# Adaptive-norm transformer block with a top-2 mixture of experts: router scores with tokens on the partitions, reordered routing steps, eight record buffers, and a sum made by accumulating transfers

**Trace summary.** How to read it: one execution, slowest core, us unless ns; L and a number is a source line. 1 busy time by engine, 2 the same in 40 slices (tenths; PEclk the granted TensorE clock), 3 DMA queues, 4 the chain that set the end, 5 groups by cost and what they waited for, 6 DMA issues and landing times. The chain is left out here.

```text
span 1142.2 us, 26897 instructions
## 1 busy us (share of the span) xinstructions
PE 993.3 (87%) x6583; PEld 895.8 (78%) x6583; DVE 887.8 (78%) x2559; ACT 816.7 (72%) x2060; POOL 552.0 (48%) x841
## 2 busy tenths in 40 slices
PE   4449999999999999999999999999898467778870
PEld 4349999999999999999999999999544167767870
DVE  5738989898989898989898989898766445556655
ACT  2438888888888888888888888888645147656750
POOL 4224444444444445444544454445307737657674
PEclk9769999999999999999999999999989769989995
DMA  7274545454545454545455545543411286675636
GB/s 172 76 100 116 152 145 137 110 168 129 133 133 146 135 133 133 143 138 152 115 138 161 133 115 151 149 130 83 141 35 43 70 253 176 191 250 166 203 95 220
DMA packets 123269, 159.01 MB, mean 139 GB/s; under 512 B 21547, under 2 KB 76726, under 8 KB 123224
## 3 DMA queue, kind: packets, MB, share of 16 engines
q1 hardware_dynamic: 115416, 147.92, 46.8%
q0 software_dynamic: 4544, 8.47, 2.2%
q10 hardware_dynamic: 3264, 2.10, 0.7%
HBM read 48.89 MB, written 39.67 MB: 78 GB/s over the span
## 5 line engine op out<-in xcount | busy, mean ns | idle before, releaser
L627 POOL TENSOR_SCALAR probs<-probs,inv_sum 128x512 f32<-128x512 f32 (+3 forms) x512 | 268.0, 537 | 408.9 <-DVE inv_sum L750 408.9
L707 ACT ACTIVATE probs<-probs,neg_max 128x512 f32<-128x512 f32 (+3 forms) x512 | 285.2, 567 | 18.6 <-DVE neg_max L765 16.9
L765 DVE CUSTOM_DVE_ANT_0 probs<-ps_scores,mask 128x512 f32<-128x512 f32 (+3 forms) x512 | 238.2, 484 | 27.7 <-issue 13.5
L746 DVE TENSOR_TENSOR pt_lo<-ps_probsT,pt_hi 128x896 fp32r<-128x896 f32 (+1 forms) x256 | 207.8, 823 | 63.4 <-ACT pt_hi L686 59.9
L686 ACT ACTIVATE pt_hi<-ps_probsT 128x896 fp32r<-128x896 f32 (+1 forms) x256 | 166.7, 703 | 107.0 <-PE ps_probsT L861 107.0
L838 PE MATMUL ps_scores<-k_twice,q_both 128*128 128x256 f32 (+2 forms) x512 | 163.6, 330 | 15.3 <-issue 13.5
L92 PE MATMUL ps_out<-pt_hi,v_hi 128*128 128x256 f32 (+2 forms) x512 | 167.2, 327 | 2.3 <-DVE pt_lo L746 2.2
L93 PE MATMUL ps_out<-pt_lo,v_hi 128*128 128x256 f32 (+2 forms) x512 | 166.5, 325 | 0.0
L94 PE MATMUL ps_out<-pt_hi,v_lo 128*128 128x256 f32 (+2 forms) x512 | 166.5, 325 | 0.0
L861 PE MATMUL ps_probsT<-ident,probs 128*128 128x128 f32 x1280 | 160.8, 272 | 0.5 <-POOL probs L627 0.5
L839 PE MATMUL ps_scores<-k_pad,q_both 128*128 128x256 f32 (+2 forms) x512 | 161.2, 325 | 0.0
(11 more groups left out here) (203 smaller groups left out, 2249.5 us busy)
## 6 DMA issues: line engine op xcount, KB each, us to landing
k_twice<-k_hi SPq DMA_DIRECT2D x256, 128.0 KB, 2.3
hT<-split_weights SPq DMA_DIRECT2D x39, 512.0 KB, 3.8
slots<-empty_records SPq DMA_DIRECT2D x32, 520.0 KB, 3.2
w_in<-aw SPq DMA_DIRECT2D x64, 256.0 KB, 2.7
k_pad<-k_lo SPq DMA_DIRECT2D x128, 128.0 KB, 2.4
split_weights<-weight_split SPq DMA_DIRECT2D x32, 256.0 KB, 2.5
tile_in<-slots SPq DMA_DIRECT2D x39, 130.0 KB, 3.2
h_in<-hT SPq DMA_DIRECT2D x8, 512.0 KB, 2.9
```

The source lines that it names most:

```text
L627: nc.gpsimd.tensor_scalar(probs[u][:, at], probs[u][:, at], inv_sum[:, u, k:k + 1], 1.0, ALU.mult, ALU.mult).then_inc(normed, 1)
L707: nc.scalar.activation(probs[u][:, s_cols(qt)], probs[u][:, s_cols(qt)], ACT.Exp, bias=neg_max[:, u, k:k + 1], scale=-1.0, accum_out=row_s ...
L746: nc.vector.tensor_tensor(pt_lo[:, a:b], ps_pt[:, a:b], f32(pt_hi[:, a:b]), ALU.subtract).then_inc(pt_lo_done, 1)
L765: nc.vector.tensor_tensor_reduce(probs[u][:, s_cols(qt)], ps_s[k % 2][:, 0:WIDTH[qt]], mask[:, S - WIDTH[qt]:S], -SM_SCALE, HUGE, ALU.add, ...
```

**Old kernel.**

- time, median of 3 runs: 1143.24 us (1141.36 to 1144.5)
- the profiled execution: 1143.93 us, span 1142.2 us
- PE busy: 993.3 us (87% of the span)
- DVE busy: 887.8 us (78%)
- ACT busy: 816.7 us (72%)
- POOL busy: 552.0 us (48%)

**Task.**

```python
x = L0_attn_x                                    # (8, 512, 128)
mod = (_silu(L0_c) @ L0_wmod).reshape(L0_c.shape[0], 6, 1, -1)
sa, ca, ga, sb, cb, gb = (mod[:, 0], mod[:, 1], mod[:, 2], mod[:, 3], mod[:, 4], mod[:, 5])
ga = (2 * (ga >= 0) - 1) * jnp.maximum(jnp.abs(ga), 0.25)
gb = (2 * (gb >= 0) - 1) * jnp.maximum(jnp.abs(gb), 0.25)
h = _layernorm(x, axis=-1) * (1 + ca) + sa
x = x + ga * attention(h, W_K, W_Q, W_V, W_O)
h = _layernorm(x, axis=-1) * (1 + cb) + sb
# the experts, over all T = 4096 tokens:
score = jax.nn.relu(xf @ rw1 + rb1) @ rw2 + rb2  # (T, 8)
_, topi = jax.lax.top_k(score, 2)
mask = jnp.zeros(score.shape, bool).at[jnp.arange(T)[:, None], topi].set(True)
gate = jax.nn.softmax(jnp.where(mask, score, -jnp.inf), axis=-1)
for e in range(8):
    y = jax.nn.relu(xf @ W1[e] + b1[e]) @ W2[e] + b2[e]
    out = out + gate[:, e:e + 1] * y
x = x + gb * out
```

**Change tried.**

- The table of biases in memory goes. The biases are loaded once, broadcast, into on-chip memory, GpSimd copies the first layer's beside them, and each tile's bias buffer is filled from there. The table of gates is turned on TensorE in the first stage and stored from rows, not element by element in attention.
- The router's second layer has the hidden values as the stationary operand and gives scores with tokens on the partitions; the bias is added on the way out of PSUM, and the turning of the scores through TensorE goes.
- The steps of routing are reordered on all engines: slots are found a step earlier, 16 of the 64 scatters are issued between the steps (4, 6, 6) where 8 were, and 24 of the first 40 are left for after the last norm where 32 were.
- Records and biases have eight buffers in place of six.
- The rows are stored in eight transfers behind tiles 1 to 8, not one behind tile 2, and read back in eight behind tiles 14 to 21, not one behind tile 19.
- At the end only the first choice's answers are read plainly. GpSimd's queue reads the second choice's and adds them in the transfer; GpSimd's eight additions go.

```diff
@@ -102,7 +102,6 @@
...
-                bias_rows=nc.dram_tensor("bias_rows", (E, P, BIASES), F32, kind="Internal").ap(),
...
@@ -118,7 +117,7 @@
...
-            rw2=sb("rw2_sb", [P, FT, E]), rb1=sb("rb1_sb", [P, FT]), rb2=sb("rb2_sb", [E, 1]),
+            rw2=sb("rw2_sb", [P, FT, E]), rb1=sb("rb1_sb", [P, FT]), rb2=sb("rb2_sb", [P, E]),
...
@@ -231,7 +230,7 @@
...
-        sign, size = sb("gate_sign", [P, 2, B]), sb("gate_size", [P, 2, B])
+        sign, size, gates = sb("gate_sign", [P, 2, B]), sb("gate_size", [P, 2, B]), sb("gates", [B, D])
...
-                sp.dma_start(keep["rb2"][:], dram["rb2"].rearrange("(e a) -> e a", a=1)).then_inc(r_loaded, 16)
+                sp.dma_start(keep["rb2"][:], dram["rb2"].unsqueeze(0).to_broadcast([P, E])).then_inc(r_loaded, 16)
...
@@ -279,8 +279,11 @@
...
+            sp.wait_ge(gates_ready, 1)
+            sp.dma_start(dram["gate_rows"], gates[:]).then_inc(gates_stored, 16)
             sp.wait_ge(r_loaded, 5 * 16)
...
         @block.gpsimd
@@ -373,6 +376,8 @@
                         ln_rows(nc, vec, keep, ln, LN_GROUP_OF[b], b)
                 vec.wait_ge(weights_hi, n + 1)
...
+            vec.wait_ge(gates_turned, 1)
+            nc.vector.tensor_copy(gates[:], bank[3][0:B, 0:D]).then_inc(gates_ready, 1)
...
@@ -409,7 +414,9 @@
...
                 last.then_inc(weights_done, 1)
-            pe.wait_ge(weights_lo, 3)
+            pe.wait_ge(weights_lo, 4)
+            pe.wait_ge(mod_step, 5)
+            nc.tensor.transpose(bank[3][0:B, 0:D], mod[:, GATE_B, :], ident[:]).then_inc(gates_turned, 1)
             for b in range(B):
                 ln_turn(nc, pe, keep, ln, b, bank[0:3])
 
...
@@ -587,11 +594,6 @@
...
-            with nc.allow_non_contiguous_dma("tables of biases and gates"):
-                sp.dma_start(dram["bias_rows"][:, :, 0:D], dram["b2"].unsqueeze(1).to_broadcast([E, P, D])).then_inc(tables, 16)
-                sp.dma_start(dram["bias_rows"][:, :, D:BIASES].rearrange("e p k -> p e k"), keep["b1"][:]).then_inc(tables, 16)
-                sp.dma_start(dram["gate_rows"].rearrange("b d -> d b"), keep["mod"][:, GATE_B, :]).then_inc(tables, 16)
-
...
@@ -915,7 +916,7 @@
...
-        IN, W1S, OUT = 6, 4, 4
+        IN, W1S, OUT = 8, 4, 4
...
+        biases = sb("biases", [P, E, BIASES])
...
+        PER_STEP = [4, 6, 6]
...
+            sp.dma_start(biases[:, :, 0:D], dram["b2"].unsqueeze(0).to_broadcast([P, E, D])).then_inc(bias_loaded, 16)
             for i in range(N):
                 if i == 0:
                     sp.wait_ge(hidden, W1S * FT)
                     sp.wait_ge(table_ready, 2)
+                    sp.wait_ge(bias_loaded, 16)
+                    sp.wait_ge(b1_copied, 1)
...
@@ -1030,24 +1036,23 @@
...
-                sp.dma_start(bias_in[i % IN][:], dram["bias_rows"][bass.ds(e, 1), :, :].rearrange("a p n -> p (a n)")).then_inc(tile_in[i % IN], 16)
+                sp.dma_start(bias_in[i % IN][:], biases[:, bass.ds(e, 1), :].rearrange("p a n -> p (a n)")).then_inc(tile_in[i % IN], 16)
...
-                if i == 2:
-                    sp.wait_ge(ln["rows"], B)
-                    sp.dma_start(dram["rows"].rearrange("(n p) d -> p n d", p=P), x[:]).then_inc(rows_stored, 16)
-                if i == FULL_TILES + IN:
-                    sp.wait_ge(rows_stored, 16)
-                    sp.dma_start(x[:].rearrange("p (b t) d -> p b (t d)", t=NT),
-                                 dram["rows"].rearrange("(b p t) d -> p b (t d)", p=P, t=NT)).then_inc(rows_loaded, 16)
+                if 1 <= i <= B:
+                    b = i - 1
+                    sp.wait_ge(ln["rows"], b + 1)
+                    sp.dma_start(dram["rows"][b * S:(b + 1) * S, :].rearrange("(t p) d -> p t d", p=P), x[:, tiles_of(b), :]).then_inc(rows_stored, 16)
+                if FULL_TILES < i <= FULL_TILES + B:
+                    b = i - FULL_TILES - 1
+                    sp.wait_ge(rows_stored, B * 16)
+                    sp.dma_start(x[:, tiles_of(b), :].rearrange("p t d -> p (t d)"),
+                                 dram["rows"][b * S:(b + 1) * S, :].rearrange("(p t) d -> p (t d)", p=P)).then_inc(rows_loaded, 16)
...
             for b in range(B):
-                for k in range(CHOICES):
-                    at = k * TOKENS + b * S
-                    to = acc[:, b, :] if k == 0 else f32(hT[:, b, 0, :])
-                    sp.dma_start(to, dram["answers"][at:at + S, :].rearrange("(p t) d -> p (t d)", t=NT)).then_inc(back[b], 16)
...
@@ -1055,18 +1060,20 @@
...
         def _(pool):
-            def scatter(b, t, k):
-                tile = b * NT + t
-                nc.gpsimd.indirect_dma_start(out=dram["slots"], out_offset=bass.IndirectOffsetOnAxis(ap=slot[:, k, tile:tile + 1], axis=0),
-                                             in_=records[:, k, tile, :], in_offset=None).then_inc(scattered[b >= EARLY], 16)
-
-            def scatter_sequence(b):
-                g = [hi > b for lo, hi in PICKS].index(True)
-                pool.wait_ge(slots_ready, g + 1)
-                pool.wait_ge(rows_copied, CHOICES * (b + 1))
-                for t in range(NT):
-                    for k in range(CHOICES):
-                        scatter(b, t, k)
+            todo = [(b, t, k) for b in range(B) for t in range(NT) for k in range(CHOICES)]
+            waited = []
+
+            def scatters(n):
+                for b, t, k in todo[:n]:
+                    g = [hi > b for lo, hi in PICKS].index(True)
+                    if b not in waited:
+                        pool.wait_ge(slots_ready, g + 1)
+                        pool.wait_ge(rows_copied, CHOICES * (b + 1))
+                        waited.append(b)
+                    tile = b * NT + t
+                    nc.gpsimd.indirect_dma_start(out=dram["slots"], out_offset=bass.IndirectOffsetOnAxis(ap=slot[:, k, tile:tile + 1], axis=0),
+                                                 in_=records[:, k, tile, :], in_offset=None).then_inc(scattered[b >= EARLY], 16)
+                del todo[:n]
 
             for e in range(E):
                 nc.gpsimd.memset(rank[:, e:e + 1], float(E - e)).then_inc(consts, 1)
@@ -1087,17 +1094,16 @@
                 nc.gpsimd.iota(steps[:], pattern=[[TILE, steps_of]], base=base, channel_multiplier=0,
                                allow_small_or_imprecise_dtypes=True).then_inc(consts, 1)
             for b in range(LAG, B):
-                if b == B - 1:
-                    scatter_sequence(0)
+                if b > LAG + 2:
+                    scatters(PER_STEP[b - LAG - 3])
                 ln_rstd(nc, pool, keep, ln, b, tiles_of(b))
                 if b == LAG:
                     for k in range(CHOICES):
                         nc.gpsimd.iota(records[:, k, :, AT_ROW:AT_ROW + 1].bitcast(I32), pattern=[[S, B], [P, NT]],
                                        base=k * TOKENS, channel_multiplier=1)
-            for b in range(1, EARLY):
-                scatter_sequence(b)
-            late = [(b, t, k) for b in range(EARLY, B) for t in range(NT) for k in range(CHOICES)]
-            ready = 0
+                    pool.wait_ge(bias_loaded, 16)
+                    nc.gpsimd.tensor_copy(biases[:, :, D:BIASES], keep["b1"][:]).then_inc(b1_copied, 1)
+            scatters(CHOICES * EARLY * NT - sum(PER_STEP))
             for i in range(1, N + 3):
                 m = i - 1
                 if m < N and m >= FULL_TILES:
@@ -1113,18 +1119,11 @@
...
-                        pool.wait_ge(slots_ready, g + 1)
-                        pool.wait_ge(rows_copied, CHOICES * PICKS[g][1])
-                        ready = g + 1
-                    scatter(b, t, k)
-                late = late[take:]
+                scatters(4 if i < 3 else 2)
             for b in range(B):
-                pool.wait_ge(back[b], CHOICES * 16)
-                nc.gpsimd.tensor_tensor(acc[:, b, :], acc[:, b, :], f32(hT[:, b, 0, :]), ALU.add).then_inc(both, 1)
+                pool.wait_ge(first_back[b], 16)
+                nc.gpsimd.dma_start(acc[:, b, :], dram["answers"][TOKENS + b * S:TOKENS + (b + 1) * S, :].rearrange("(p t) d -> p (t d)", t=NT),
+                                    accum_op=ALU.add).then_inc(back[b], 16)
 
         @block.scalar
         def _(act):
@@ -1139,25 +1138,24 @@
                 n = group_size(g)
                 nc.scalar.activation(gap_exp[g % 2][:, 0:n], gap[g % 2][:, 0:n], ACT.Exp).then_inc(exp_ready, 1)
 
-            for s in range(LAG, B + LAG + 2):
+            for s in range(LAG, B + LAG + 1):
                 b = s - LAG
                 if b < B:
                     copy_rows(b)
-                if s + 1 < B:
-                    gate_acc(nc, act, keep, 0, s + 1, (s + 1) % 2)
-                if b < B:
                     for f in range(FT):
                         act.wait_ge(hidden, b * FT + (f + 1))
                         wait(act, scored, b - 1)
                         nc.scalar.activation(relu[b % 2][:, f, :], ps_h[f][:], ACT.Relu,
```

(114 more changed lines are left out.)

**Forecast.** Attention was taken as bound by TensorE and the engines around it, with gains where they stand still: 13 - 1 + 10 + 20 + 3 = 45 us, so 1143 - 45 = 1098 us, range 1080 to 1119 us.

**After the run.** Faster: a run takes 4.0% less time than it did.

The changed kernel takes 1095.86 us (median of 4 runs, 1094.93 to 1101.45) against 1142.3 us for the kernel before (4 runs, 1141.02 to 1144.5): a ratio of 0.960 with an interval of 0.957 to 0.964. The forecast was 1098 us, range 1080 to 1119. The profiled executions, 1143.93 us before and 1096.37 us after, have spans of 1142.2 and 1094.6 us.

What follows compares the result with a forecast made beforehand.

Steps and rivals of the forecast that it cites:

- The standstill at the start of attention: Near attention's start all engines idle at least 10 us; without the element-wise tables, taken as the cause, 13 us come back.
- the 1 us set aside for turning the gates in preparation: In preparation, before attention: turning the gates was to cost about 1 us, subtracted from the gains.
- Routing: GpSimd's scatters set the tiles' start; with 24 left of 32 at 1.28 us each, the last comes 10 us earlier.
- an even trade against shorter steps: In routing, shorter steps may give 1 us more; extra scatters between the steps may hold a norm back by as much.
- The tiles: TensorE waits 30.9 us for records; two more buffers and row transfers in pieces remove about two thirds, 20 us.
- The other suspect: In the tiles, row transfers in pieces, credited together with two more buffers for 20 us, with no separate size.
- The tail: GpSimd's additions slow VectorE's products; sixteen alone need 11 us, but the accumulating transfer follows the plain one: 3 us gain.
- The way to a slower kernel: Accumulating transfers cost some 30 us in the tail, TensorE's stall stays in attention, tiles bound elsewhere: 1150 us; slower 0.03.

**Why the prediction was right, and what its parts were worth.**

The forecast was 1098 us, the sum of four separate gains, and 1095.86 us was measured. The main cause of the outcome is two of the four: eight record buffers in place of six, and the three stores of tables that are gone from the start of attention, above all one of 4 KB in 4-byte pieces. With six buffers put back alone the kernel took 1121.34 us, 25.5 us more; with the three stores of tables put back alone it took 1112.02 us, 16.2 us more. Taken as adding up, that is 41.7 us of the 46.4 between the medians. That the total came within 2.2 us is in part luck: the forecast was too low by 9.0 us in attention and the tiles and too high by 6.2 us in routing and the tail, and these errors cancelled.

**The standstill at the start of attention: forecast 13 us less 1 us in preparation, measured 15.5 us.** The reason was right in the main. Before, every engine was idle for over 10 us around 70 to 80 us while the transfer engines were over 90% busy. The step took the element-wise tables as the cause because they were the only transfers there that do not recur. That was not so: the 512 KB broadcast of the second layer's biases in the same turn does not recur either, and it had a share. With the store of the gates alone put back (1024 elements of 4 bytes) the kernel took 1107.08 us in a single run, 11.2 us more, and attention ended 9.3 us later in the trace; with the biases' pieces of 16 bytes as well 1107.85 us and 8.3 us; with the broadcast of 512 KB in pieces of 512 bytes too, 1112.02 us and 14.7 us. So 4 KB cost 9 to 11 us, and the 128 times larger broadcast 4 to 6 us more. The term was a little small. TensorE's own wait there was 13.5 us, and its granted clock was at its lower level (0.50) when work resumed, from 80 to 85 us, so idle time was not the whole price. And the 1 us set aside for turning the gates in preparation did not appear: attention's first product starts at 48.52 us, before the change at 48.71 us. The Trainium skill says on its page "DMA: Bandwidth & Descriptors", in the section "Specifications", that a transfer wants pieces of at least 512 B for its full rate, and that smaller ones are read, modified and written. For the 4-byte pieces the runs agree on the low rate, and none shows the reading and rewriting. The pieces of 16 bytes, equally below that size and as many, added nothing that could be seen beside the gates' store; without it they were not run, so no run here shows their price by themselves.

**Routing: forecast 10 us, measured 6.1 us; this is the term that was mis-sized.** Eight fewer scatters stand behind the last norm, and they do cost what was said: 24 run from 860.13 to 889.63 us, 1.28 us each. But measured from attention's end the last norm came 4.2 us later than before (79.5 us against 75.3). The forecast had put such a delay down to scatters between the steps, as an even trade against shorter steps. It was something else in the diff: GpSimd waits, between the first and the second norm of routing, for the broadcast of biases, which is queued behind 4.5 MB of weights and gates. That wait is 13.21 us long, and VectorE's next norm stood 6.6 us for it. With that copy moved two norms later, the last norm and the first tile came 4.5 us earlier in the trace; the median, 1093.58 us, is too near to show it by itself. The last norm then stands 74.7 us behind attention's end, so the shorter steps and the scatters between them did come out about even, as forecast. The router's new second layer and the new order of the steps were not put back alone, so their separate worth is not shown.

**The tiles: forecast 20 us, measured 25.5 us.** The reason was right and the size a bit low. Before, TensorE waited 30.9 us for records between 940 and 1112 us, in 20 waits. In both kernels a tile's record load may go out only when the answers of the tile that last used its buffer have landed. In the kernel before, with six buffers, the last load went out at 1095.61 us and TensorE took the tile up at 1099.05, 3.4 us later, as long as a load takes to land (median 3.3 us). With eight, it went out at 1045.40 and was used at 1052.17 us, 6.8 us later. The pace over the last 25 tiles went from 4.54 to 3.67 us. The forecast turned the waits themselves into a gain and took two thirds of them. More came back than the waits shown: behind the fourteenth tile TensorE's waits for records fell by 18.4 us (from 18.8 to 0.4) and the 25 tiles by 21.9 us, and with six buffers put back alone 20.2 us of waits cost 25.0 us. A likely reason is that every wait also held up the engines behind, as GpSimd's waits for the rectified values fell from 27.6 us to 4.8 us between the fourteenth tile and the end; no run tests it by itself. Only 3.5 us of the gain lies ahead of the fourteenth tile (68.8 us from the first to it before, 65.3 after), since that tile waits for 24 scatters, most of which GpSimd issues two to a tile, in its turn: TensorE stands 13.58 us there now, where it stood 2.96 us. The other suspect, the rows in eight transfers and not in one, is worth some 4 us: with one transfer each way put back alone the kernel took 1100.99 us, 5.1 us more by the medians, with the tiles 4.0 us longer in the trace, and intervals that overlap.

**The tail: forecast 3 us, measured 0.7 us.** Half of the step held. Without GpSimd's additions VectorE's 16 operations ran at 0.69 us each, where they had taken up to 1.75 us beside them, so its part fell from 18.1 to 11.9 us (1120.81 to 1138.9, and 1079.78 to 1091.7). The Trainium skill, page "GPSIMD Engine Reference", section "1. Specifications", has GpSimd share its interfaces to on-chip memory with VectorE, with contention where VectorE's instruction has two inputs there. The two durations agree. But VectorE began 13.0 us behind the last scatter of answers, before only 7.1 us. The accumulating transfer waits for the plain one, and then took 8.6 us to land (median) where the plain ones of before took 5.1 and 5.7. Nearly the whole saving went into that. Each of these durations is from the two traces; the tail was not put back alone.

The way to a slower kernel that the prediction named, accumulating transfers at some 30 us, did not come: the eight were issued in 8.6 us and the last had landed 9.2 us after that.

**What to carry to other kernels.**

Where every engine stands still and the transfer engines do not, look for small pieces in the queue and not only for bytes: here 4 KB in 4-byte pieces held up attention for 9 us, and turning them first on TensorE cost nothing that could be seen. Where an engine waits for a load as long as the load takes to land, compare the moment of issue with the moment of use; if a buffer's release sets the issue, more buffers can be worth more than the sum of the waits shown, here 25.0 us for 20.2. And when a change adds a wait to an engine that works in order, see what else stands behind it: a wait for a bias table delayed a norm that had nothing to do with it.

**What the hardware showed that was not expected.**

- 1024 elements of 4 bytes held attention's end back by 9.3 us (11.2 us of the whole time, in one run), and 1024 pieces of 16 bytes beside them added nothing to that (8.3 us with both; 12.0 us of the whole time). Why is not shown: one goes to eight rows of 512 bytes, the other is spread over rows of 528 bytes, and the 16-byte pieces were not run alone.
- Accumulating transfers of 256 KB, with the plain reads beside them, took 8.6 us to land at the median. The core moved 190 to 273 GB/s in the middle of that stretch, where the first stores of the output go out too, and mostly 350 to 410 in the reads of the kernel before.
